# Graph attention and a mixture of experts: TensorE's expert loop unrolled, expert numbers in three register loads

## The edit

All 27 numbers of the early slots are loaded at once, in the last attention chunk behind the scores of its last key block. The loop of four turns becomes straight code. The numbers of slots 27 to 46 are loaded before slot 27 and those of slots 47 to 66 (from HALF) behind step i = 43.

```diff
+    HALF = EARLY + (SLOTS - EARLY) // 2
...
+            early = []
+
             def chunk(c, last=False):
...
                     if last and u == G - 3:
                         pe.wait_ge(sched_done, 1)
                         scores(c, G - 1)
+                        early.extend(load_experts(0, EARLY))
...
-            expert_of = dict(enumerate(load_experts(0, 7)))
+            expert_of = dict(enumerate(early))
             for i in range(EARLY):
                 expert_in(i, i % 8, expert_of.get(i - 1))
-                if i % 8 == 7:
-                    count = min(8, EARLY - i)
-                    expert_of.update(zip(range(i, i + count), load_experts(i, count)))
                 expert_out(i, i % 8, expert_of.get(i - 3))
...
             expert_in(EARLY, EARLY % 8, expert_of[EARLY - 1])
             pe.wait_ge(sched_done, 2)
-            turns = (SLOTS - EARLY) // 8 - 1
-            with pe.Fori(0, turns) as turn:
-                i = turn * 8 + EARLY
-                expert_of_turn = load_experts(i - 3, 11)
-                for k in range(8):
-                    expert_out(i + k, (EARLY + k) % 8, expert_of_turn[k])
-                    expert_in(i + (k + 1), (EARLY + k + 1) % 8, expert_of_turn[k + 3])
-            first = EARLY + 8 * turns
-            expert_of = dict(zip(range(first - 3, SLOTS), load_experts(first - 3, SLOTS + 3 - first)))
-            for i in range(first, SLOTS + 3):
+            expert_of.update(zip(range(EARLY, HALF), load_experts(EARLY, HALF - EARLY)))
+            for i in range(EARLY, SLOTS + 3):
                 expert_out(i, i % 8, expert_of[i - 3])
                 expert_in(i + 1, (i + 1) % 8, expert_of.get(i))
+                if i == HALF - 4:
+                    expert_of.update(zip(range(HALF, SLOTS), load_experts(HALF, SLOTS - HALF)))
```

More of the change, by code:

```diff
@@ L705, in transpose_rows, with load_experts @@
                 last.then_inc(xt_ps, 1)
+            def load_experts(first, count):
+                return load_values(mybir.EngineType.PE, 1, first, count, E - 1)
+            early = []
             def chunk(c, last=False):
@@ L774, in expert_out @@
                     last.then_inc(y_ps, 1)
-            def load_experts(first, count):
-                return load_values(mybir.EngineType.PE, 1, first, count, E - 1)
-            expert_of = dict(enumerate(load_experts(0, 7)))
+            expert_of = dict(enumerate(early))
             for i in range(EARLY):
                 expert_in(i, i % 8, expert_of.get(i - 1))
-                if i % 8 == 7:
-                    count = min(8, EARLY - i)
-                    expert_of.update(zip(range(i, i + count), load_experts(i, count)))
                 expert_out(i, i % 8, expert_of.get(i - 3))
```

## The program it belongs to

```python
x = x + gnn(layernorm(x), adj, Wq, Wk)          # x: 3327 x 128, adj: 3327 x 3327
x = x + ffn(layernorm(x)[None], gate_w, gate_b, w1, w2, w3)[0]

def gnn(f, adj, Wq, Wk):
    Qn, Kn = cos_normalize(f @ Wq.T), cos_normalize(f @ Wk.T)
    att = softmax(where(adj > 0, Kn @ Qn.T, NEG), axis=1)
    prop = where_row_has_an_edge(att @ f, f)
    return 0.5 * prop + 0.5 * f

def ffn(x, gate_w, gate_b, w1, w2, w3):          # 16 experts, hidden 256
    probs = softmax(x @ gate_w + gate_b)
    dispatch = top-2 of probs, normalised
    expert_out = (silu(x @ w1[e]) * (x @ w2[e])) @ w3[e]      # for each expert e
    return sum over e of dispatch[e] * expert_out[e]
```

## Baseline

| | |
|---|---|
| median of 3 runs | 472.82 us |
| the profiled execution, its own time | 473.16 us |
| its span | 471.5 us |
| PE, DVE, ACT, POOL busy | 87%, 79%, 67%, 58% of the span |
| chain that ended last | PE 46%, DVE 21%, issue 15%, DMA 6%, ACT 6%, POOL 3% |
| mean granted clock of TensorE | 0.968 of full speed |

### One profiled run, no edit

One profiled execution on the slowest core, in us unless ns is written; L12 is line 12 of the kernel. 1 busy time (PEld: TensorE's weight loads), 2 busy tenths in 40 slices (PEclk: granted clock), 3 DMA queues, 4 the chain that ended last, 5 costly groups with the idle time before them and its releaser, 6 DMA issues.

```text
span 471.5 us, 15088 instructions
## 1 busy us (share of the span) xinstructions
PE 409.2 (87%) x4868; PEld 347.9 (74%) x4869; DVE 371.3 (79%) x1112; ACT 316.5 (67%) x792; POOL 273.4 (58%) x350
## 2 busy tenths in 40 slices
PE   1787899999999999999999999996887978889910
PEld 0555798999999999999999999996464545656600
DVE  5899979797979888997979888885677846667615
ACT  1776767687777868686777768683565657777800
POOL 4545824175757475565757474663567777566620
PEclk9999999999999999999999999998799999999965
DMA  8500488646647565647556572201222333222049
GB/s 236 211 0 3 157 274 318 220 146 214 182 174 228 175 207 199 218 155 245 175 181 200 186 215 110 67 14 34 59 76 73 137 110 96 69 74 82 26 119 315
DMA packets 43957, 70.48 MB, mean 149 GB/s; under 512 B 5066, under 2 KB 27229, under 8 KB 43796
## 3 DMA queue, kind: packets, MB, share of 16 engines
q1 hardware_dynamic: 34740, 54.00, 37.3%
q0 software_dynamic: 5776, 14.38, 8.5%
q10 hardware_dynamic: 3408, 1.70, 1.2%
HBM read 60.29 MB, written 10.82 MB: 151 GB/s over the span
## 4 chain that ended last, share of the span: by engine, by line
PE 46%; DVE 21%; issue 15%; DMA 6%; ACT 6%; POOL 3%; DVEq 1%; SPq 1%; POOLq 0%; ACTq 0%
DVE p_lo L1034 4%; PE bank L634 4%; PE bank L629 4%; PE o_ps L663 4%; PE o_ps L664 4%; PE o_ps L665 4%; PE bank L631 4%; PE bank L630 4%; DVE mask L1027 3%; PE bank L747 3%; PE bank L760 3%; PE bank L749 2%; PE bank L748 2%; DMA qk_hi<-expert_rows 2%; ACT bank L876 2%
## 5 line engine op out<-in xcount | busy, mean ns | idle before, releaser
L875 ACT ACTIVATE p_hi<-bank 128x512 f16<-128x512 f32 x169 | 101.1, 598 | 62.7 <-PE bank L634 61.5
L1034 DVE TENSOR_TENSOR p_lo<-bank,p_hi 128x512 f16<-128x512 f32 x169 | 115.8, 686 | 28.8 <-ACT bank L876 27.8
L663 PE MATMUL o_ps<-f_aug,p_hi 128*128 128x129 f16 x676 | 124.3, 219 | 2.8 <-DVE p_lo L1034 2.8
L664 PE MATMUL o_ps<-f_aug,p_hi 128*128 128x128 f16 x676 | 124.3, 221 | 0.0
L665 PE MATMUL o_ps<-f_aug,p_lo 128*128 128x129 f16 x676 | 123.7, 219 | 0.0
L876 ACT ACTIVATE bank<-bank 128x512 f32<-128x512 f32 x169 | 100.9, 597 | 0.0
L629 PE MATMUL bank<-qk_hi 128*128 (+1 forms) x338 | 92.2, 273 | 2.7 <-DVE mask L1027 2.7
L634 PE MATMUL bank<-id,mask 128*128 128x128 f16 x676 | 93.2, 220 | 0.0
L631 PE MATMUL bank<-qk_hi,qk_lo 128*128 (+1 forms) x338 | 92.4, 273 | 0.0
L630 PE MATMUL bank<-qk_lo,qk_hi 128*128 (+1 forms) x338 | 92.3, 273 | 0.0
L540 POOL DMA_INDIRECT expert_rows<-adj_sb,y_idx x67 | 65.4, 976 | 31.9 <-issue 21.4
(11 more groups left out here) (191 smaller groups left out, 890.2 us busy)
## 6 DMA issues: line engine op xcount, KB each, us to landing
adj_sb<-in_adj_dram SPq DMA_DIRECT2D x24, 768.0 KB, 5.1
adj_sb<-in_adj_dram SPq DMA_DIRECT2D x12, 1024.0 KB
adj_sb<-in_adj_dram SPq DMA_DIRECT2D x12, 767.0 KB, 5.5
w_raw<-in_L_ffn_w_dram POOLq DMA_DIRECT2D x12, 512.0 KB, 5.8
adj_sb<-routed_rows SPq DMA_DIRECT2D x67, 65.0 KB, 1.9
out_dram<-x_sb SPq DMA_DIRECT2D x5, 320.0 KB, 5.4
qk_hi<-expert_rows SPq DMA_DIRECT2D x4, 320.0 KB, 8.0
qk_lo<-expert_rows ACTq DMA_DIRECT2D x4, 320.0 KB, 8.6
```

What stands on the lines that cost most here:

```text
L663: nc.tensor.matmul(o_ps[:, a, 0:D + 1], p_hi[:, b, at], f[:, 0:D + 1], start=first, stop=False)
L664: nc.tensor.matmul(o_ps[:, a, 0:D], p_hi[:, b, at], f[:, LO:LO + D], start=False, stop=False)
L875: nc.scalar.activation(p_hi[:, b, :], bank[b][:, :], ACT.Exp).then_inc(p_hi_done, 1)
L1034: nc.vector.tensor_tensor(p_lo[:, b, :], bank[b][:, :], p_hi[:, b, :], ALU.subtract).then_inc(p_lo_done, 1)
```

## Measured

The edit cost 1.2% of the run time.

The changed kernel takes 479.15 us (median of 6, 478.06 to 479.71) beside 473.28 us before: 1.0119 times as long (95% interval 1.0103 to 1.0136), where 469.8 us was forecast. The profiled execution's span is 477.8 us, 6.3 us longer.

What follows compares the result with a forecast made beforehand. It took TensorE's pauses to count only where GpSimd's scatters had caught up and wait for TensorE. 6.1 less 1.1 less 2.0 is 3.0 us off, passing unchanged to the end: 469.8 us, range 468.2 to 471.6.

Steps and rivals of the forecast that it cites:

- the middle load: Load of twenty numbers in mid-stretch on TensorE: about 2.0 us, in the open.
- counter-case: Numbers cost more in long loads, early loads delay last chunk's routing (1.5 us), middle load 4 us: near 473.5 us; slower 0.04.
- the first late load as hidden behind the scatters: Twenty numbers before tile 27 instead of 11: about 1 us more, mostly hidden behind GpSimd's scatters.
- the four later pauses: TensorE's four loads after the first, with the loop's jumps: 6.1 us, about 1.6 at each turn and 1.1 at the last.
- the 1.1 in its sum: Amount taken off the 6.1 us saving, beside 2.0; the prediction ties it to no load.
- the early load: 27 numbers in the last attention chunk hold TensorE about 2.7 us, but last values wait anyway: 0 to 0.5 us.

## Looking back

### Why the prediction was wrong

**The main cause.** A register load of this table was cheap from every start tried on a multiple of four numbers and slow from every other, and the change moved the late loads from starts at 24, 32, 40, 48 and 56 to starts at 27 and 47. There 20 numbers took 5.08 and 4.84 us by the loads' own rows. Each of the two idles TensorE for 4.1 to 4.3 us, then two tiles run at half the clock; 6.7 us each, 13.4 together, where the five late loads before cost 7.2. With the same straight code and the same number of loads, but the late ones begun at 24 and 40 and made longer, the kernel took 468.57 us, 0.992 of the time before, where the change as made took 1.012. That is near the 469.8 us that was forecast.

**Wrong: the price of a number in the middle load.** The prediction took 1.09 us for 11 numbers, 0.1 us each, and carried it over to 20 numbers, 2.0 us; it cost 6.7. The sample began at 56. From a multiple of four that price was about right: 19 numbers from 48 took 1.92 us by their own row, 23 from 44 took 2.21, 27 from 40 took 2.45 and 11 in straight code 1.31, which is 0.07 us for each further number ((2.45 - 1.31) / 16); 24 from 24 took 1.74, less than these would give. From other starts 4 numbers took 1.26 us (from 23, in the kernel before), 10 took 2.51, 20 took 4.84 to 5.08 and 26 took 6.17, which is 0.22 us for each further number ((6.17 - 1.26) / 22). The trace of before held the sign: its load of 8 numbers from 15 took 2.00 us and idled TensorE 1.37, the load of 11 from 56 took 1.43 and idled it 0.92; SyncE took 0.53 us for 8 numbers from 16 and 1.76 for 8 from 27. The prediction's counter-case, that a number costs more in a long load, with 4 us for the middle one, was nearer in size and wrong in the reason: with 11 numbers cut to 10 and begun one later, the pause trebled.

The Trainium skill, Runtime: NRT & Kernel Launch, section "Instruction fetch mechanics", gives about 200 ns a register for this instruction, "even for bulk". Its section "Terms" has these loads come from HBM; this table lies in SBUF. The slow loads here are near that figure at 0.22 us, the cheap ones at 0.07 us are not.

**Missing from the sum: the clock.** The prediction had no term for it. Behind a pause of 4.1 us the granted clock was 0.50, 1.2 GHz, and two tiles came 2.6 us apart in place of 1.40: 2.4 us a load, over a third of its cost. Behind the pause of 1.72 us it stayed at 1.00. In between it went either way: it stayed at 1.00 behind a pause of 2.67 us in the changed kernel and fell to 0.50 behind one of 2.60 us in the kernel with its late loads begun at 24 and 40. The Trainium skill, TensorE: Matmul & The Clock Gate, section "What's actually happening", calls the throttled state the default that activity releases; the rows agree, with 0.50 behind the idle 4.1 us and 1.00 again in the row from 424.50, with TensorE busy in between.

**Wrong: the first late load as hidden behind the scatters.** The prediction put about 1 us more on the load before tile 27 and held it mostly hidden, since GpSimd's scatters still ran back to back there; only TensorE's later pauses were to count. It cost 6.7 us, and all of it counted: from the first late load on, TensorE's 33 tiles took 6.4 us longer than before, and the span 6.3. With only the second load moved to a multiple of four (48) the kernel took 1.0014 of before, with both 0.9921; the first alone made some 4.4 us of that, or a little more, since the second was longer there. The rows of before show why. TensorE's tiles were 1.40 us apart while the scatters still came every 1.28 us:

```profile
386.45 0.39 PE L760 MATMUL bank<-id,adj_sb 128*128 128x128 f32 x2
...
393.45 0.39 PE L760 MATMUL bank<-id,adj_sb 128*128 128x128 f32 x2
```

That is five tiles in 7.00 us, the pace that they keep to the end: TensorE was not waiting for the scatters. The scatters, the faster of the two, were going to catch up with it in any case (behind 397.80), so a pause of TensorE moves the end whether it comes before that or after. That TensorE's pauses set the end was right; that the first one would not was wrong.

**Right: what the loop and its loads cost.** It put 6.1 us on the four later pauses. With the loop unrolled and the loads left as they were, eight tiles with their load took 11.98 us in place of 12.8 in the loop, and the kernel 0.9941 of before: 2.8 us off, and from the first late load on TensorE's tiles took 2.8 us less (60.32 for 63.12). One instruction queue took three more packets (19 for 16) in the changed kernel and in every variant of it, the slow and the faster ones alike. What the 1.1 in its sum (6.1 less 1.1 less 2.0) stands for the prediction does not say.

**Right in size, by a price that held by luck: the early load.** 27 numbers in the last attention chunk were to hold TensorE 2.7 us, nearly all covered by a later wait. The load took 2.55 us and idled TensorE 1.12, and TensorE reached the first late load 0.2 us earlier than before. But it began at number 0. In the one run with 26 of the numbers begun at number 1, their load took 6.17 us, the idle time there was 5.31, the clock fell to 0.50, and the kernel took 483 us.

### What to carry to other kernels

Merging small register loads saves their number, but the price of one depends on where it starts: take the cost from a load that begins where the new one will, or pad or overlap the loads so that they begin on multiples of four numbers (moving one start by a single number took some 5 us off here). Look for the loads' own rows under the tile that they read, before inferring their cost from the idle time of the engine. A pause of 4 us on TensorE is to be priced with the tiles at half the clock that follow it. An engine's pause is hidden behind another engine only if the first waits for the second; that the second is busy back to back was not enough here. When a few samples of one instruction do not lie on one line (8 numbers 2.00 us, 11 numbers 1.43 us), the model lacks a variable, and longer instances must not be priced by it.

### What the runs showed of the hardware

- A load of registers from a table in SBUF took TensorE's queue 0.07 us for each further number from starts on a multiple of four numbers (0, 24, 32, 40, 44, 48, 56) and 0.22 us from the others tried (1, 7, 15, 23, 25, 26, 27, 33, 41, 47, 49, 57), for one table of 4-byte numbers. SyncE's loads of 8 numbers agree: 0.53 us from 8 and 16, 1.67 to 1.83 us from 27, 35, 43, 51 and 59. Why the start matters the traces do not show.
- A turn of a loop of eight tiles with its load took 12.8 us and the same tiles as straight code with the same load 11.98 us: 0.8 us a turn for the loop.
